# A two-layer graph network with mixtures of experts on one core: expert loads issued earlier, and the shift between a tile's steps carried across loop bodies

### What does this kernel compute?

```python
x = x + _L0_gnn_ref(_layernorm(x), src, dst, ...)
x = x + _L0_ffn_ref(_layernorm(x))     # 6 experts, three products each:
#   h1 = relu(f @ w1[e] + b1[e]); h2 = relu(h1 @ w2[e] + b2[e]); out = h2 @ w3[e] + b3[e]
x = x + _L1_gnn_ref(_layernorm(x), ..., src, dst)
x = x + _L1_ffn_ref(_layernorm(x))     # 16 experts, two products each:
#   h = relu(x @ w1[e] + b1[e]) (512 wide); out = h @ w2[e] + b2[e]; then a layer norm
# each token takes its top 2 experts, weighted by a softmax over the two
```

### What was edited?

Weights of the first four tiles and all the biases are loaded in the `route` block, the weights as soon as the plan is ready; the rows of the first four tiles at the start of `run_experts`. The loop then loads four tiles further on. `across` replaces `in_turn` on TensorE and ScalarE: the steps are shifted through all tiles, with a part before the loop and a part after it. To make room in SBUF, `nb_parts` is allocated after the experts' stage, and `w12` and `pos` outside it.

```diff
+def load_weights(sp, s, m, e, wts, rows_in):
+    at = 0
+    for name, n, kc in [(name, n * 128, kc) for name, _, n, kc in m.hidden] + [(m.out, D, m.out_chunks)]:
+        src = s.ins[name][bass.ds(e, 1)].rearrange("x (c k) n -> k (x c) n", k=128)
+        sp.dma_start(wts[:, at:at + kc * n].rearrange("p (c n) -> p c n", c=kc), src).then_inc(rows_in, 16)
+        at += kc * n
@@ route, SyncE
+            load_biases(nc, sp, s, m, early)
+            sp.wait_ge(planned, 1)
+            for u in range(SL):
+                e = sp.value_load(expert[0:1, u:u + 1], min_val=0, max_val=X - 1)
+                load_weights(sp, s, m, e, early.wts[u], early.rows_in[u])
@@ run_experts, SyncE
-            sp.dma_start(obias[:], ...).then_inc(e_consts, 16)
-            ... (the biases)
-            with sp.Fori(0, bodies(sp)) as b:
+            for u in range(SL):
+                sp.dma_start(xr[u][:], load_rows(u, u)).then_inc(rows_in[u], 16)
+            with sp.Fori(0, last_body(sp)) as b:
                 for u in range(SL):
-                    i = b * SL + u
+                    i = b * SL + (SL + u)
                     e = sp.value_load(expert[0:1, bass.ds(i, 1)], min_val=0, max_val=X - 1)
-                    row = sp.value_load(start[0:1, bass.ds(i, 1)], min_val=0, max_val=X * REGION - TT)
-                    sp.wait_ge(out_sum, OPEN + b * SL + u + 1 - SL)
-                    sp.dma_start(xr[u][:], ...).then_inc(rows_in[u], 16)
-                    ... (the weights)
+                    frm = load_rows(u, i)
+                    sp.wait_ge(out_sum, OPEN + b * SL + u + 1)
+                    sp.dma_start(xr[u][:], frm).then_inc(rows_in[u], 16)
+                    load_weights(sp, s, m, e, wts[u], rows_in[u])
@@ run_experts, TensorE
-            with pe.Fori(0, bodies(pe)) as b:
...
-                in_turn(SL, [turn] + [hidden(k, int(starts[k])) for k in range(L)] + [output])
+            def turn(t):
+                pe.wait_ge(rows_in[t.u], t.body() * n_in + n_in)
+                pe.wait_ge(eT_ready, t.count(2))
...
+            across(pe, last_body(pe), [turn] + [hidden(k, int(starts[k])) for k in range(L)] + [output])
+def across(eng, last, steps):
+    ahead = len(steps) - 1
+    for turn in range(ahead):
+        for lag, step in enumerate(steps[:turn + 1]):
+            step(Tile(0, turn - lag))
+    with eng.Fori(0, last) as b:
+        for u in range(SL):
+            for lag, step in enumerate(steps):
+                step(Tile(b, u + ahead - lag))
+    for u in range(SL):
+        for lag, step in enumerate(steps):
+            if u + ahead - lag < SL:
+                step(Tile(last, u + ahead - lag))
```

More of the change, by code:

```diff
@@ L1028, in _ @@
                 next_turn()
+class Shared:
+    pass
 class Mixture:
@@ L1040, in __init__, with stage_mixture, load_biases, route @@
         self.width = sum(n * kc * 128 for _, _, n, kc in hidden) + out_chunks * D
-def stage_mixture(nc, s, m, second):
+def stage_mixture(nc, s, m, second, w12, pos):
     with ExitStack() as ctx:
-        X = m.experts
+        X, H = m.experts, m.hidden
         sb = lambda name, shape, dt: ctx.enter_context(nc.sbuf_tensor(m.prefix + name, shape, dt))
-        w12, pos = sb("w12", [TP, NT, 2], F32), sb("pos", [TP, 2 * NT], I32)
+        sem = lambda name: ctx.enter_context(nc.semaphore(m.prefix + name))
         expert, start, tiles = sb("expert", [1, TM], I32), sb("start", [1, TM], I32), sb("tiles", [1, 1], I32)
[L1055 to L1063, removed]
+        early = Shared()
+        early.wts = [sb(f"wts{u}", [128, m.width], F32) for u in range(SL)]
+        early.bias = [sb(f"bias{k}", [128, X, n], F32) for k, (_, _, n, _) in enumerate(H)]
+        early.obias = sb("obias", [128, X, D], F32)
+        early.rows_in, early.e_consts = [sem(f"rows_in{u}") for u in range(SL)], sem("e_consts")
+        route(nc, s, m, second, w12, pos, expert, start, tiles, early)
+        run_experts(nc, s, m, second, expert, start, tiles, early)
+def load_biases(nc, sp, s, m, early):
+    sp.dma_start(early.obias[:], rows(s.ins[m.out_bias].rearrange("x d -> (x d)"), 128)).then_inc(early.e_consts, 16)
+    with nc.allow_non_contiguous_dma(reason="biases by partition"):
+        for k, (_, bname, n, _) in enumerate(m.hidden):
+            for f in range(n):
+                sp.dma_start(early.bias[k][:, :, f], s.ins[bname][:, f * 128:(f + 1) * 128].rearrange("x p -> p x")).then_inc(early.e_consts, 16)
+def load_weights(sp, s, m, e, wts, rows_in):
[4 more added lines that the diff above has]
+        at += kc * n
+def route(nc, s, m, second, w12, posy, expert, start, tiles, early):
     X = m.experts
@@ L1103, in route @@
             "consts", "moments", "scales", "xn_ready", "turned", "xT_ready", "scored", "taken")]
-        masked, masks, picked, carried, ranked, placed, counted, gaps, faded, sent = [sem(n) for n in (
-            "masked", "masks", "picked", "carried", "ranked", "placed", "counted", "gaps", "faded", "sent")]
+        masked, masks, picked, carried, ranked, placed, counted, gaps, faded, planned, sent = [sem(n) for n in (
+            "masked", "masks", "picked", "carried", "ranked", "placed", "counted", "gaps", "faded", "planned", "sent")]
         n_consts = 32 if second else 64
@@ L1401, in plan_tiles @@
                 dve.drain()
-                nc.vector.tensor_copy(tiles[:], begins[0:1, X:X + 1])
+                nc.vector.tensor_scalar(tiles[:], begins[0:1, X:X + 1], 1.0, None, ALU.subtract)
                 nc.vector.tensor_tensor(past[:], bc(begins[0:1, 1:X + 1], 1, TM), bc(s.iota[0:1, 0:TM], 2, X), ALU.is_le)
@@ L1415, in plan_tiles @@
                 dve.drain()
-                nc.vector.scalar_tensor_tensor(out=start[:], in0=first_f[:], scalar=float(TT), in1=expert_f[:], op0=ALU.mult, op1=ALU.add)
+                nc.vector.scalar_tensor_tensor(out=start[:], in0=first_f[:], scalar=float(TT), in1=expert_f[:], op0=ALU.mult, op1=ALU.add).then_inc(planned, 1)
             def move_places():
@@ L1458, in _, with run_experts @@
             move_places()
-def run_experts(nc, s, m, second, expert, start, tiles):
+def run_experts(nc, s, m, second, expert, start, tiles, early):
     X, H = m.experts, m.hidden
@@ L1468, in run_experts @@
         slots = lambda name, shape, n=SL: [sb(f"{name}{u}", shape, F32) for u in range(n)]
-        xr, wts, y = slots("xr", [128, TH, D]), slots("wts", [128, m.width]), slots("y", [128, TH, D])
+        wts, bias, obias, rows_in, e_consts = early.wts, early.bias, early.obias, early.rows_in, early.e_consts
+        xr, y = slots("xr", [128, TH, D]), slots("y", [128, TH, D])
         eT = slots("eT", [128, 2, TT], 2)
         h = [slots(f"h{k}_", [128, n, TT], 2) for k, (_, _, n, _) in enumerate(H)]
-        bias = [sb(f"bias{k}", [128, X, n], F32) for k, (_, _, n, _) in enumerate(H)]
-        obias = sb("obias", [128, X, D], F32)
-        rows_in = [sem(f"rows_in{u}") for u in range(SL)]
         y_out, y_all = [sem(f"y_out{u}") for u in range(SL)], sem("y_all")
-        e_consts, e_turned, eT_ready, out_sum, y_ready = [sem(n) for n in ("e_consts", "e_turned", "eT_ready", "out_sum", "y_ready")]
+        e_turned, eT_ready, out_sum, y_ready = [sem(n) for n in ("e_turned", "eT_ready", "out_sum", "y_ready")]
         hid_sum, hid_ready = [[sem(f"{n}{k}") for k in range(L)] for n in ("hid_sum", "hid_ready")]
@@ L1489, in run_experts @@
         hid = [[ps[:, 4 + 2 * k + z * banks[k]:4 + 2 * k + (z + 1) * banks[k], :].rearrange("p b (f n) -> p (b f) n", f=2) for z in range(2)] for k in range(L)]
-        bodies = lambda eng: (eng.value_load(tiles[0:1, 0:1], min_val=1, max_val=TM) + (SL - 1)) // SL
+        last_body = lambda eng: eng.value_load(tiles[0:1, 0:1], min_val=0, max_val=TM - 1) // SL
         block = ctx.enter_context(nc.Block())
@@ L1497, in _, with load_rows @@
                 sp.sem_inc(y_out[u], 16)
[L1498 to L1502, removed]
-            with sp.Fori(0, bodies(sp)) as b:
+            def load_rows(u, i):
+                row = sp.value_load(start[0:1, i:i + 1] if isinstance(i, int) else start[0:1, bass.ds(i, 1)], min_val=0, max_val=X * REGION - TT)
+                return s.xs[bass.ds(row, TT), :].rearrange("(z p) d -> p z d", p=128)
+            for u in range(SL):
+                sp.dma_start(xr[u][:], load_rows(u, u)).then_inc(rows_in[u], 16)
+            with sp.Fori(0, last_body(sp)) as b:
                 for u in range(SL):
-                    i = b * SL + u
+                    i = b * SL + (SL + u)
                     e = sp.value_load(expert[0:1, bass.ds(i, 1)], min_val=0, max_val=X - 1)
-                    row = sp.value_load(start[0:1, bass.ds(i, 1)], min_val=0, max_val=X * REGION - TT)
-                    sp.wait_ge(out_sum, OPEN + b * SL + u + 1 - SL)
[L1509 to L1516, removed]
+                    frm = load_rows(u, i)
+                    sp.wait_ge(out_sum, OPEN + b * SL + u + 1)
+                    sp.dma_start(xr[u][:], frm).then_inc(rows_in[u], 16)
```

(103 more changed lines are left out.)

### Where does the old version spend its time?

How to read it: one execution, slowest core, us unless ns; L and a number is a source line. 1 busy time by engine, 2 the same in 40 slices (tenths; PEclk the granted TensorE clock), 3 DMA queues, 4 the chain that set the end, 5 groups by cost and what they waited for, 6 DMA issues and landing times. The chain is left out here.

```text
span 2533.8 us, 33738 instructions
## 1 busy us (share of the span) xinstructions
PE 1857.1 (73%) x9039; PEld 1382.5 (55%) x9039; DVE 1413.5 (56%) x4261; ACT 441.7 (17%) x1052; POOL 1039.2 (41%) x1051
## 2 busy tenths in 40 slices
PE   5287887877887788883438856699999870999930
PEld 4144444444444444452327744599999760888830
DVE  6366666666666666675731027888888471000027
ACT  2000000000000000001213315333333110222210
POOL 1677777777777777740620026000000053000045
PEclk9698898898888888896569987799999975999975
DMA  7355555555555555532246542790000014566623
GB/s 204 103 150 151 149 149 147 149 152 148 150 155 156 156 148 150 147 105 74 82 123 219 180 135 71 235 312 0 0 0 0 5 61 148 190 206 201 200 80 101
DMA packets 280622, 335.11 MB, mean 132 GB/s; under 512 B 66634, under 2 KB 238914, under 8 KB 280427
## 3 DMA queue, kind: packets, MB, share of 16 engines
q1 hardware_dynamic: 206100, 175.34, 23.0%
q0 software_dynamic: 49824, 135.05, 19.6%
q10 hardware_dynamic: 24646, 24.17, 2.9%
HBM read 219.62 MB, written 115.22 MB: 132 GB/s over the span
## 5 line engine op out<-in xcount | busy, mean ns | idle before, releaser
L506 POOL DMA_INDIRECT f_buf<-ftab,scol x806 | 793.4, 984 | 288.3 <-issue 245.2
L616 PE MATMUL ps<-f_buf,f_hot_e 128*128 128x265 f32 x1632 | 385.0, 394 | 8.9 <-DVE f_buf L770 8.9
L616 PEld LDWEIGHTS ps<-f_buf,f_hot_e 128*128 128x128 f32 x1632 | 316.9, 195 | 81.5 <-DVE f_buf L770 19.5
L900 PE MATMUL ps<-nb_parts,g_counts 128*120 128x256 bf16 x2550 | 306.7, 273 | 0.0
L900 PEld LDWEIGHTS ps<-nb_parts,g_counts 128*120 128x120 bf16 x2550 | 283.5, 133 | 1.9
L770 DVE TENSOR_TENSOR f_buf<-f_buf,ps 128x1024 f32<-128x1024 f32 x204 | 235.3, 1216 | 17.7 <-ACT ps L654 17.7
L595 PE MATMUL ps<-f_diag,f_ones 128*128 128x512 f32 x204 | 158.6, 922 | 98.0 <-DVE f_diag L734 98.0
L996 DVE TENSOR_SCALAR g_cell_hot<-nb_table,g_now 128x250 bf16<-128x250 int16 x816 | 229.5, 281 | 0.0
L586 PE MATMUL ps<-ident,f_left 128*128 128x512 f32 x204 | 139.9, 824 | 107.1 <-ACT f_left L645 107.1
L995 DVE TENSOR_SCALAR g_src_hot<-nb_table,g_now 128x128 bf16<-128x128 int16 x816 | 201.5, 247 | 29.0 <-PE ps L891 28.6
L1610 DVE TENSOR_TENSOR y_y<-ps,y_obias 128x256 f32<-128x256 f32 x72 | 27.2, 419 | 306.2 <-PE ps L1559 306.2
(11 more groups left out here) (447 smaller groups left out, 2545.3 us busy)
## 6 DMA issues: line engine op xcount, KB each, us to landing
y_wts<-in_L_ffn_w_dram SPq DMA_DIRECT2D x72, 512.0 KB, 5.7
xs<-zero_rows SPq DMA_DIRECT2D x33, 1024.0 KB, 11.2
x_wts<-in_L_ffn_expert_w_dram SPq DMA_DIRECT2D x84, 256.0 KB, 4.3
xs<-zero_rows SPq DMA_DIRECT2D x51, 400.0 KB, 4.4
f_buf<-ftab,scol POOLq DMA_INDIRECT x806
ys<-zero_rows SPq DMA_DIRECT2D x51, 224.0 KB, 4.9
y_xr<-xs SPq DMA_DIRECT2D x36, 256.0 KB, 2.8
ys<-y_y ACTq DMA_DIRECT2D x36, 256.0 KB, 5.2
```

What stands on the lines that cost most here:

```text
L506: nc.gpsimd.indirect_dma_start(out=buf[u][:, j, :], out_offset=None, in_=s.ftab, in_offset=bass.IndirectOffsetOnAxis(ap=s.scol[:, b * CB + ...
L616: last = nc.tensor.matmul(acc, hot_e[b.side][:, j, :], buf[b.slot][:, j, :], start=j == 0, stop=j == CB - 1)
L900: last = nc.tensor.matmul(acc[b.side], counts[b.side][:, t, :], s.parts[:, t, n, :], start=t == 0 and n == 0, stop=t == NT - 1 and n == PA ...
```

### What were the times without the change?

| | before |
|---|---|
| median time | 2548.0 us |
| profiled execution: its time / its span | 2535.53 us / 2533.8 us |
| TensorE matmul busy | 1857.1 us, 73% of the span |
| VectorE, GpSimd, ScalarE busy | 1413.5, 1039.2, 441.7 us |
| granted TensorE clock, mean | 0.852 |
| first stage, weight loads `x_wts`: median from issue to landing | 4.3 us (84 of 256 KB) |
| second stage, weight loads `y_wts`: median from issue to landing | 5.7 us (72 of 512 KB) |
| first stage, TensorE waiting for `x_wts` | 65.9 us in 14 waits, the longest 46.3 (ahead of the first tile) |
| second stage, TensorE waiting for `y_wts` | 60.5 us in 2 waits, the longest 57.2 (ahead of the first tile) |

### What was expected?

The prediction took TensorE to bound the kernel where the change acts. Its terms, 118 + 29 - 15 - 16 - 11, summed to +105 us, so 2653 us, with a range of 2605 to 2705 us.

### Did it help?

The kernel now needs 5.7% more time.

The changed kernel takes 2690.7 us (median of 9 runs, 2681.16 to 2697.61) beside 2547.2 us before (10 runs, 2536.37 to 2551.05): 1.057 times as long, 95% interval 1.055 to 1.059, or 143.5 us more.

The account below looks back on a forecast made before the run.

Parts of the forecast that it names:

- 118 and 29 us: First experts' stage: 24 x (5.7 - 0.8) = +118 us for waits on reloads, +29 us for a lower TensorE clock.
- The lost distance turns a hidden load into a wait, 24 times: First stage: tile i's output product directly precedes tile i+4's transposes in its slot; reload becomes a wait for 24 of 28 tiles.
- The size of the wait, 5.7 us: First stage, per reloaded tile: issue 1.7 us, landing 4.3 us at the median, less with one load in flight; 5.7 us taken.
- The clock, 1.2 us a tile: First stage: TensorE idle half the time, so clock falls as to 0.67 elsewhere; estimated 1.2 us a tile, +29 us.
- The second stage gains 31 us, and its reloads just hide: Second stage: 7.4 us turn hides a 7.1 us load; eight boundaries return 1.9 us each, -15 us; start, -16 us.
- The first stage's start gains 11 us: Start of the first experts' stage: 11 us of waiting goes, counted as -11 us.

### Why was the prediction right in direction and cause, and short in size?

Main cause. In the first experts' stage each tile now waits for the whole reload of its slot. With four steps shifted through all tiles and four slots, TensorE's list reads: output product of tile i, then at once the transposes of tile i+4, in the slot that product has just freed. The trace has 24 such waits, 160.2 us in all. With nothing changed but the order within a turn, on TensorE and ScalarE, output product first and transposes last, the waits were gone and the kernel took 2493.0 us instead of 2690.7; with two products between, the waits fell to 2.9 us and it took 2595.4 us. Between those three the time follows the work that lies between freeing and use: 0, 3.5 and 8.9 us. The early loads are not to blame: alone they took 2519.1 us, 0.990 of the time before (0.987 to 0.993).

The two windows below show the first stage from its first transposes to the end of its last output product, before and after (span, length, busy and count of TensorE's matmuls, of its weight loads, of VectorE, ScalarE and GpSimd; granted clock, DMA share, GB/s):

```profile
1307.62:1495.72 188.10, 165.47 (x784) 140.76 (x784) 28.91 (x93) 62.13 (x140) 0.00 (x0) 0.97 0.58 186
...
1308.68:1684.24 375.56, 215.02 (x784) 176.45 (x784) 37.23 (x104) 63.23 (x140) 0.00 (x0) 0.75 0.27 87
```

The stage is 187.5 us longer: 137.9 us more of idle time (160.5 instead of 22.6) and 49.5 us more for the same 784 matmuls, which is the clock (with the gaps filled it went away, below). The forecast had 118 and 29 us for these two.

Point by point:

- **The lost distance turns a hidden load into a wait, 24 times.** Right. The prediction read it from the diff and from an output product that ended 7.0 us ahead of the transposes that needed its slot, while only 1.42 us showed as a wait. The number of waits is exactly 24.
- **The size of the wait, 5.7 us.** This term was too small: the waits are 6.7 us in the mean. The prediction took 1.7 us until the last load is issued, and for its landing less than the median of 4.3 us, since only one load would be in flight. Measured: 0.2 us until the first of the slot's four loads is issued, 1.5 us more until the last, and 4.9 us at the median until that last one lands (5.2 us before). The 4.3 us is the median over all three weight loads of a slot, and TensorE waits for the last of them. Nor is a load ever alone: the four loads of a slot and a tile's output store, 256 KB each, are in flight together. The DMA engines are busy 0.27 of the stage, but 0.95 of these 4 us in the middle of one reload of the changed kernel:

```profile
1412.00:1416.00 4.00, 0.00 (x0) 0.00 (x0) 0.00 (x0) 0.00 (x0) 0.00 (x0) 0.71 0.95 286
```

The right size could be read before the change. The transposes that showed a wait of 1.42 us began when their load had landed, so the whole 7.0 us from freeing to use was the reload.
- **The clock, 1.2 us a tile.** The granted clock fell as said, to 0.73 in the middle of the stage (the prediction pointed at a stretch with 0.67), but the matmuls took 49.5 us longer, 2.1 us for each of the 24 tiles, so this term was 20 us too small. With the gap filled by 60 extra transposes the clock stayed at 1.00, and the kernel took 2648.3 us, 42 us less (35 us less if each is compared with the kernel before as measured beside it); the stage itself was 43 us shorter. The two levels are seen in single products: 634 ns at the median in the first group of the changed kernel's tiles, mostly at 1.2 GHz, and 379 in the last, at 2.4. The Trainium skill describes this in "TensorE: Matmul & The Clock Gate", section "HAM oscillation — how this bites in real kernels": a wait for a load makes the next tile start at the lower clock, each time anew. The trace agrees, with 3.26 us for the first eight products after a wait and 1.89 for the last eight.
- **The second stage gains 31 us, and its reloads just hide.** Right: 29.1 us, of which 15.5 at the start and the rest at the boundaries, where the eight waits were 1.7 us each, not the 1.9 that the prediction took. The waits that are left sum to 3.9 us in 7 places. Three steps leave one turn, about 7.4 us, between freeing and use, and that is just enough.
- **The first stage's start gains 11 us.** 9.1 us up to the first transposes, and 12.0 us up to the second tile's. With the early loads alone some of it was given back, since VectorE's table work (until 1329.2 us of that span) holds up the first outputs and TensorE then waits 4.0 us.

The predicted total was +105 us, the measured one +143.5. The two terms that were too small, 20 us each in the first stage, account for the 38 us between them.

### What carries over to other kernels?

Before a shift between steps is carried across loop bodies, count on the in-order engine what stands between the step that frees a slot and the step that needs it again: with S slots and S steps, and the oldest tile's step last in each turn, it is nothing. Either the ring must be longer than the pipeline by enough to cover a reload (not tried here), or the freeing step must come first in a turn; here the second, which costs no memory, turned 1.057 into 0.981 of the time before. Small waits in a trace don't show how much latency is being hidden, so measure from freeing to use, not the wait; where a wait shows at all, that time is the load's own, and it will be the new wait once nothing stands between.

### What did the runs show of the hardware?

A stage's mean DMA share doesn't say how full the DMA engines are while a load is in flight. The median landing of a 256 KB weight load was 4.3 us with the engines busy 0.59 of the time (before), 0.31 (changed) and 0.73 (output product first), each from 1340 to 1460 us. In each of the three, though, the loads of one slot are in flight together with a store, and in the middle of a reload the engines are 0.84 to 0.95 busy: 0.94 before (1331 to 1337 us), 0.95 changed (1412 to 1416 us), 0.84 with the output product first (1404 to 1408 us). Within a reload of the changed kernel the first, second and third weight load land 3.1, 4.4 and 4.9 us after their issue, at the median. In none of these reloads is one load alone in flight.

A whole reload of 1 MB in four transfers of 256 KB took 5.8 to 7.0 us from its first issue to its last landing, 6.4 at the median, in the changed kernel, where no other slot's loads were in flight. The Trainium skill, "DMA: Bandwidth & Descriptors", section "Anatomy of one DMA — SWDGE (gpsimd) path", gives about 2 us plus bytes over 436 GB/s for one transfer issued by GpSimd. An estimate from it is 4.4 us for 1 MB in one transfer, some 2 us less than these four loads from SyncE took; 1.5 us of the 6.4 pass before the last of the four is issued, and no run here separates the rest.

Here, filling a wait gave TensorE's useful work the higher clock back only when the filling reached almost to the end of the wait. Without the extra transposes and the wait, the time from one reloaded tile's transposes to the next is 7.9 us in the changed kernel, 7.3 us with 36 extra transposes and 2.6 us left open, and 5.6 us with 60 and 0.1 us left open, in the mean. The mean granted clocks, 0.73, 0.87 and 1.00, put the middle one too high, since such a window holds the filling as well as the useful work.
